# A 4-layer linear-attention encoder with experts: entry rows made on TensorE, weights folded within the first layers, the next entry moved into the layers, a fused leave

## The edit

- Entry of the first step: the two modulation rows that it needs come from one product per chain, with the condition's column broadcast as weights, so the result lies on all partitions. The gates and the other rows are computed later; the rows still go to DRAM and back, for the next steps and for the leave, after all folds.
- Weights: the biases enter through a second product with a one-row matrix; the high part is taken from PSUM by ScalarE, the low part by VectorE (it was GpSimd, from SBUF). Folds 0 and 1 come first, 2 and 3 in the first attention, 4 to 7 within the layers of the first step. The loads of weights and constants are split by layer or by use.
- Entry of later steps: its statistics, scaling and sum are called in the layers of the step before, on a second copy of x per chain, with two fused operations per tile in place of a scaling and two adds or products over both tiles.
- Leave: x times the gate row is done by GpSimd, and the division by the norm and the sum are one VectorE operation per tile. The experts' transposed tokens are scaled by ScalarE, not VectorE.
- The loop over phases is replaced by one written order per step, for all engines.

```diff
...
-SPREAD = (2, 2, 4, 8)
+SPREAD = (4, 4, 8)
...
-        fold = sb("fold", [P, 2 * LAYERS, P])
...
+        fold = flat(M[:, 6:8, :])[:, 0:2 * LAYERS * P].rearrange("p (n f) -> p n f", f=P)
+        bias = flat(M[:, :, :])[0:1, 0:LAYERS * (QKV + FF)].rearrange("p (l n) -> p l n", n=QKV + FF)
+        gates = H[0:BATCH, 3 * CH * T:3 * CH * T + 4 * D]
         sgn, lnf = gates[:, 0:2 * D], gates[:, 2 * D:4 * D]
+        unit = sb("unit", [1, P])
...
-            b.xe = sb("x" + n, [P, TILES, D + 1])
-            b.x = b.xe[:, :, 0:D]
+            b.xe = [sb(f"x{n}{k}", [P, TILES, D + 1]) for k in range(2)]
...
             sync.dma_start(c_in[:, :], cond).then_inc(s_k, 16)
-            sync.dma_start(K[:, :], consts).then_inc(s_k, 16)
-            sync.dma_start(wm[:, :], wmod).then_inc(s_wm, 16)
+            sync.dma_start(K[:, 0:C_FIRST], consts[:, 0:C_FIRST]).then_inc(s_k, 16)
+            sync.dma_start(wm[:, 0:2 * D], wmod[:, 0:2 * D]).then_inc(s_wm, 16)
+            for n, a in enumerate((ln1_s, ln1_b, ln2_s, ln2_b)):
+                sync.dma_start(par[n * LAYERS:(n + 1) * LAYERS, :], a).then_inc(s_par, 16)
+            sync.dma_start(K[:, C_FIRST:], consts[:, C_FIRST:]).then_inc(s_pos, 16)
...
             sync.wait_ge(s_modsb, MOD_STEPS)
             sync.dma_start(rows, modp[:, :]).then_inc(s_saved, 16)
             sync.wait_ge(s_saved, 16)
-            tiles_in = x_in.rearrange("b (t p) f -> p (b t) f", p=P)
-            k = CHAINS * TILES
-            first = 0
-            for n, spread in zip(SPREAD, s_spread):
-                if spread is s_spread[-1]:
-                    sync.dma_start(Xv[:, k:, :], tiles_in[:, k:, :]).then_inc(s_x, 16)
-                    sync.wait_ge(s_low, 2 * LAYERS)
-                sync.dma_start(M[:, first:first + n, :], rows[first:first + n, :].rearrange("(a s) n -> a s n", a=1)
-                               .to_broadcast([P, n, MOD])).then_inc(spread, 16)
-                first += n
+            sync.wait_ge(s_foldps, 2 * LAYERS)
+            for n in (1, 0, 2):
+                first = sum(SPREAD[:n])
+                sync.dma_start(M[:, first:first + SPREAD[n], :], rows[first:first + SPREAD[n], :]
+                               .rearrange("(a s) n -> a s n", a=1).to_broadcast([P, SPREAD[n], MOD]))\
+                    .then_inc(s_spread[n], 16)
...
+            def high(n):
+                l, k = n // 2, n % 2
+                act.wait_ge(s_foldps, n + 1)
+                w = (wqkv_hi, w1_hi)[k][:, l, :]
+                act.activation(w, fold_ps[n].ps[:, 1, 0:w.shape[-1]], ACT.Copy).then_inc(s_high, 1)
...
+            def tokensT(b, i):
+                act.wait_ge(b.s_tps.sem, b.s_tps.value(i, 2 * LAYERS + 1))
+                s = seq_of(b, i)
+                act.activation(b.xT, b.ps[:, 0, 0:T], ACT.Identity, scale=scaleT[:, s:s + 1],
+                               bias=shiftT[:, s:s + 1]).then_inc(b.s_xT.sem, 1)
...
+            def in_shift(b, i):
+                rows_there(pool, i)
+                pool.tensor_tensor(x(b, i), mod_row(b, i, 1), pos, ALU.add).then_inc(b.s_inshift.sem, 1)
...
+            def gated(b, i):
+                rows_there(pool, i)
+                pool.wait_ge(b.s_moved.sem, b.s_moved.value(i, 2 * LAYERS))
+                pool.tensor_tensor(b.z, x(b, i), mod_row(b, i, 2), ALU.mult).then_inc(b.s_mod.sem, 1)
...
+            def fold_matrix(n):
+                l, k = n // 2, n % 2
+                sc = parT[:, 2 * k * LAYERS + l:2 * k * LAYERS + l + 1]
+                sh = parT[:, (2 * k + 1) * LAYERS + l:(2 * k + 1) * LAYERS + l + 1]
+                dve.tensor_scalar(fold[:, n, 0:P - 1], base[:, 0:P - 1], sc, None, ALU.mult)
+                dve.tensor_copy(fold[:, n, P - 1:P], sh).then_inc(s_fold, 1)
...
+            def low(n):
+                l, k = n // 2, n % 2
+                dve.wait_ge(s_high, n + 1)
+                w_hi, w_lo = ((wqkv_hi, wqkv_lo), (w1_hi, w1_lo))[k]
+                dve.tensor_tensor(w_lo[:, l, :], fold_ps[n].ps[:, 1, 0:w_lo.shape[-1]], w_hi[:, l, :], ALU.subtract)\
+                    .then_inc(s_low, 1)
...
+            def first_rows(b):
+                dve.wait_ge(s_inmod, b.c + 1)
+                dve.tensor_scalar(b.y[:, 0, :], b.ps[:, 0, D:2 * D], float(D) ** 0.5, None, ALU.add).then_inc(s_factor, 1)
+                dve.wait_ge(s_pos, 16)
+                dve.tensor_tensor(x(b, 0), b.ps[:, 0:1, 0:D].to_broadcast([P, TILES, D]), pos, ALU.add)\
+                    .then_inc(b.s_inshift.sem, 1)
+            def in_scale(b, i):
+                if i == 0:
+                    dve.wait_ge(s_factor, b.c + 1)
+                    factor = b.y[:, 0, :]
+                else:
+                    rows_there(dve, i)
+                    factor = mod_flat(b, i, 0)
+                dve.wait_ge(b.s_in.sem, b.s_in.value(i, 1))
+                for t in range(TILES):
+                    last = dve.scalar_tensor_tensor(b.zi[:, t, :], x_tile(b, i, t), b.in_mv[:, t, 0:1], factor,
+                                                    ALU.subtract, ALU.mult)
+                last.then_inc(b.s_in.sem, 1)
...
+            def in_enter(b, i):
+                dve.wait_ge(b.s_in.sem, b.s_in.value(i, 2))
+                dve.wait_ge(b.s_inshift.sem, b.s_inshift.value(i, 1))
+                dve.wait_ge(b.s_inrstd.sem, b.s_inrstd.value(i, 2))
+                for t in range(TILES):
+                    last = dve.scalar_tensor_tensor(x(b, i)[:, t, :], b.zi[:, t, :], b.in_rstd[:, t:t + 1],
+                                                    x(b, i)[:, t, :], ALU.mult, ALU.add)
+                last.then_inc(b.s_in.sem, 1)
...
-            def enter(b, i, k):
-                if k == 0:
-                    dve.wait_ge(b.s_normed.sem, b.s_normed.value(i, 1))
-                    dve.tensor_tensor(b.zi[:, :, :], b.zi[:, :, :], mod_row(b, i, 0), ALU.mult).then_inc(b.s_in.sem, 1)
-                else:
-                    dve.wait_ge(b.s_in.sem, b.s_in.value(i, 1))
-                    dve.wait_ge(b.s_biased.sem, b.s_biased.value(i, 1))
-                    dve.tensor_tensor(b.x[:, :, :], b.zi[:, :, :], b.x[:, :, :], ALU.add).then_inc(b.s_moved.sem, 1)
...
-            def leave(b, i, k):
-                if k == 0:
-                    dve.wait_ge(b.s_normed.sem, b.s_normed.value(i, LAST + 1))
-                    dve.tensor_tensor(b.z[:, :, :], b.z[:, :, :], mod_row(b, i, 2), ALU.mult).then_inc(b.s_mod.sem, 1)
...
+            def leave(b, i):
+                dve.wait_ge(b.s_mod.sem, b.s_mod.value(i, 1))
+                dve.wait_ge(b.s_biased.sem, b.s_biased.value(i, LAST))
+                dve.wait_ge(b.s_rstd.sem, b.s_rstd.value(i, LAST))
+                for t in range(TILES):
+                    last = dve.scalar_tensor_tensor(b.y[:, t, :], b.z[:, t, :], b.rstd[:, t:t + 1], b.zi[:, t, :],
+                                                    ALU.mult, ALU.add)
+                last.then_inc(b.s_moved.sem, 1)
...
+            parameters()
+            fold_matrix(0)
+            in_stats(B, 0)
+            in_stats(A, 0)
+            first_rows(A)
+            in_scale(A, 0)
+            bias_plus_one(0, 1)
+            in_enter(A, 0)
...
+                masked(A, i, 1)
+                if i + 1 < STEPS:
+                    in_stats(A, i + 1)
+                divided(A, i, 1)
...
+                masked(B, i, 2)
+                if i + 1 < STEPS:
+                    in_scale(A, i + 1)
+                move(A, i, 5)
+                divided(B, i, 2)
+                if i + 1 < STEPS:
+                    in_scale(B, i + 1)
...
+            def first_rows(b):
+                pe.wait_ge(s_condT, 2)
+                pe.wait_ge(s_wm, 16)
+                mm(b.ps[:, 0, 0:2 * D], condT_root[:, b.c:b.c + 1].to_broadcast([P, P]), wm[:, 0:2 * D]).then_inc(s_inmod, 1)
...
+            def fold_weights(n):
+                l, k = n // 2, n % 2
+                b = fold_ps[n]
+                w, width, first = (wqkv[:, l, :], QKV, 0) if k == 0 else (w1[:, l, :], FF, QKV)
+                pe.wait_ge((s_wqkv, s_w1)[k][min(l, 1)], (48, 16)[k] * (1 if l == 0 else LAYERS - 1))
+                pe.wait_ge(s_bias, 64)
+                pe.wait_ge(s_const, 4)
+                if k == 0:
+                    pe.wait_ge(s_bplus, min(l, 1) + 1)
+                if n > 1:
+                    pe.wait_ge(b.s_attT.sem, b.s_attT.value(0, 1 + n // 6))
+                pe.wait_ge(s_fold, n + 1)
+                mm(b.ps[:, 1, 0:width], fold[:, n, :], w, stop=False)
+                mm(b.ps[:, 1, 0:width], unit[:, :], bias[:, l, first:first + width], start=False).then_inc(s_foldps, 1)
...
+            condition()
+            parameters()
+            first_rows(A)
+            first_rows(B)
+            first_rows(C)
+            fold_weights(0)
+            fold_weights(1)
+            modulation(0)
+            first_rows(D_)
+            transposes(A, 0, 0)
+            project_keys(A, 0, 0)
+            project_queries(A, 0, 0)
```

(184 more changed lines are left out.)

1762 lines of the change are left out of this document (909 added, 853 removed).

## The computation

```python
# 16 sequences of 256 tokens, D = 128; LAYERS 4, 16 heads of 8, FF 512, 8 experts of width 64, top 2
mod = (silu(c) @ wmod).reshape(16, 6, 1, 128)           # c: (16, 128), wmod: (128, 768)
sa, ca, ga, sb, cb, gb = (mod[:, k] for k in range(6))
ga, gb = (sign * max(abs, 0.25) of each)
h = layernorm(x) * (1 + ca) + sa
y = sqrt(128) * h + sinusoidal_pos_emb                  # the entry
for l in range(4):
    h = layernorm(y) * ln1_s[l] + ln1_b[l]
    q, k, v = h @ Wq[l] + bq[l], h @ Wk[l] + bk[l], h @ Wv[l] + bv[l]
    qp, kp = elu(q) + 1, elu(k) + 1                     # linear attention, per head
    a = (qp @ (kp.T @ v)) / (qp @ kp.sum(tokens) + 1e-6)
    y = y + a @ Wo[l] + bo[l]
    h = layernorm(y) * ln2_s[l] + ln2_b[l]
    y = y + relu(h @ W1[l] + b1[l]) @ W2[l] + b2[l]
x = x + ga * (layernorm(y) * lnf_s + lnf_b)             # the leave
h = layernorm(x) * (1 + cb) + sb                        # tokens of the experts
p = softmax(h @ router); coef = p where among the two largest, else 0
f = sum_e coef_e * ((silu(h @ G_e) * (h @ U_e)) @ Dn_e) + (silu(h @ Gs) * (h @ Us)) @ Ds
out = x + gb * f                                        # all fp32
```

## Where the time went without the edit

| what | before |
|---|---|
| time, median of 3 | 641.19 us |
| the profiled execution: time, span | 639.92 us, 638.1 us |
| PE busy | 583.4 us (91%) |
| PE weight load busy | 538.3 us (84%) |
| DVE busy | 467.9 us (73%) |
| ACT busy | 378.0 us (59%) |
| POOL busy | 265.9 us (42%) |
| chain that ended last, by engine | PE 65%, DVE 15%, ACT 10%, issue 4%, POOL 3%, DMA 2% |

### One profiled run, no edit

The page is one execution under the profiler, slowest core; times in us unless marked ns, Lnnn a source line. Parts: engine busy times, 40 slices in busy tenths (PEclk is TensorE's granted clock), DMA queues, the critical chain, the costliest instruction groups (busy, mean ns, idle before and its releaser), DMA issues.

```text
span 638.1 us, 12632 instructions
## 1 busy us (share of the span) xinstructions
PE 583.4 (91%) x4378; PEld 538.3 (84%) x4378; DVE 467.9 (73%) x1440; ACT 378.0 (59%) x1344; POOL 265.9 (42%) x414
## 2 busy tenths in 40 slices
PE   2756999998899999998899999998989999999887
PEld 1255999997799999997798999997888999998776
DVE  5774666668997656669998566668998566668784
ACT  0658556654677566664676656664576665665431
POOL 6157533445443333455543243345442343435210
PEclk9876999999999999999999999999999999999999
DMA  9803400000000000000000000000000000000000
GB/s 278 293 26 99 129 2 1 1 2 2 1 18 18 1 2 2 1 2 0 2 17 18 2 1 1 2 3 0 2 17 2 17 1 2 1 1 2 2 16 18
DMA packets 10527, 16.01 MB, mean 25 GB/s; under 512 B 848, under 2 KB 7580, under 8 KB 10208
## 3 DMA queue, kind: packets, MB, share of 16 engines
q1 hardware_dynamic: 6304, 10.02, 4.9%
q0 software_dynamic: 1008, 2.83, 1.5%
q10 hardware_dynamic: 3152, 2.36, 1.3%
HBM read 13.07 MB, written 2.14 MB: 24 GB/s over the span
## 4 chain that ended last, share of the span: by engine, by line
PE 65%; DVE 15%; ACT 10%; issue 4%; POOL 3%; DMA 2%; DVEq 1%; SPq 0%; POOLq 0%
PE psB L1313 15%; PE psD L1313 15%; PE psA L1313 15%; PE psC L1313 14%; PE psB L1349 2%; DVE xnB L895 1%; DVE H L1051 1%; PE psA L1349 1%; PE psC L1349 1%; ACT eqkB L423 1%; POOL rstdB L662 1%; DMA wm<-in_wmod 1%; ACT L431 1%; DVEq L885 1%; PE psD L1349 1%
## 5 line engine op out<-in xcount | busy, mean ns | idle before, releaser
L662 POOL TENSOR_TENSOR rstdA<-msA,neghalf 128x2 f32<-128x2 f32 x36 | 25.1, 697 | 68.8 <-ACT eqkA L423 64.9
L662 POOL TENSOR_TENSOR rstdB<-msB,neghalf 128x2 f32<-128x2 f32 x36 | 25.1, 698 | 68.6 <-ACT eqkB L423 67.2
L662 POOL TENSOR_TENSOR rstdD<-msD,neghalf 128x2 f32<-128x2 f32 x36 | 24.9, 692 | 64.6 <-ACT eqkD L423 63.4
L662 POOL TENSOR_TENSOR rstdC<-msC,neghalf 128x2 f32<-128x2 f32 x36 | 25.1, 697 | 59.9 <-ACT eqkC L423 52.2
L423 ACT ACTIVATE eqkC<-xC 128x129 f32<-128x129 f32 x64 | 19.4, 304 | 35.3 <-DVE xC L955 35.3
L423 ACT ACTIVATE eqkA<-xA 128x129 f32<-128x129 f32 x64 | 19.3, 303 | 22.0 <-DVE xA L955 22.0
L1313 PE MATMUL psC<-w,H 128*128 128x128 f32 x256 | 31.5, 276 | 0.0
L1313 PE MATMUL psB<-w,H 128*128 128x128 f32 x256 | 31.4, 276 | 0.0
L1313 PE MATMUL psD<-w,H 128*128 128x128 f32 x256 | 31.4, 276 | 0.0
L1313 PE MATMUL psA<-w,H 128*128 128x128 f32 x256 | 31.2, 275 | 0.0
L1313 PEld LDWEIGHTS psC<-w,H 128*128 128x128 f32 x256 | 30.0, 192 | 0.7 <-ACT H L444 0.7
(11 more groups left out here) (503 smaller groups left out, 2338.6 us busy)
## 6 DMA issues: line engine op xcount, KB each, us to landing
M<-modulation_rows SPq DMA_DIRECT2D x1, 2560.0 KB, 11.3
out<-X SPq DMA_DIRECT2D x16, 128.0 KB, 1.9
M<-modulation_rows SPq DMA_DIRECT2D x2, 640.0 KB, 5.1
M<-modulation_rows SPq DMA_DIRECT2D x1, 1280.0 KB, 8.8
M<-in_attn_W ACTq DMA_DIRECT2D x1, 1024.0 KB, 16.0
w<-in_attn_W POOLq DMA_DIRECT2D x1, 1024.0 KB, 11.8
X<-in_attn_x_in ACTq DMA_DIRECT2D x1, 512.0 KB, 4.7
wm<-in_wmod SPq DMA_DIRECT2D x1, 384.0 KB, 6.4
```

The lines of the kernel that those rows point to most:

```text
L662: pool.tensor_tensor(b.rstd[:, :], b.ms[:, :], neghalf[:, :], ALU.pow).then_inc(b.s_rstd.sem, 1)
```

## On the chip

Change in run time: -0.35%.

| what | before | after |
|---|---|---|
| time, median of 8 runs each | 641.27 us | 638.74 us |
| ratio to before (95% interval) | | 0.9965 (0.9954 to 0.9977) |
| profiled execution: time, span | 639.92, 638.1 us | 638.17, 636.4 us |
| PE, PE weight load busy | 583.4, 538.3 us | 596.5, 543.5 us |
| DVE, ACT, POOL busy | 467.9, 378.0, 265.9 us | 450.1, 381.3, 265.1 us |

The account below looks back on a forecast made before the run. Prediction: TensorE starved in the entry, TensorE bounding the layers, VectorE the seams. 641 - 19 (entry) + 6 (folds) - 15 (three seams) - 2 (tail) = 611 us, 8 times in 10 between 598 and 627.

Parts of the forecast that it names:

- The entry: Start of the first step: taking the modulation rows' round trip and the gates off it saves 19 us.
- the loop's opening: Entry, where the loop over all four chains starts: about 38 us instead of 57.
- counter-case: Entry work and new order delay TensorE 6 us in each step, longer prologue cancels entry gain: 645 us; slower, chance 0.05.
- The folds in the layers: First step's layers: folds 4 to 7, each now two fp32 products, fall where TensorE has no room: +6 us.
- The rest of the first step: First step behind the loop's opening: apart from the folds' +6 us, the sum held no term for it.
- The seams: Where one step leaves and the next enters: VectorE bounds; relieved, TensorE sets the pace, 5 us at each of three, -15.
- the 14 us that I had counted: Seam: estimated VectorE work removed per step, 3.5 us per chain, moved to the layers or to ScalarE and GpSimd.
- The layers: Between seams: TensorE is the bound (39.99 of 40 us), VectorE under 70% busy, so moved VectorE work has no price.
- the two possible reasons: Layers, in the counter-case: VectorE's entry work and the new static order delay moves and scalings, 6 us in each step.
- The tail: End of the last step: a serial chain that keeps all but 2 us.

## Review

### Why the prediction missed: the steps and what the runs showed in their place

The prediction was 611 us (598 to 627); measured were 638.74 us against 641.27. The direction was right, the size was wrong twelvefold, and the range missed. The sum was -19 us for the entry, +6 for weight folds within the layers, -15 for three seams and -2 for the tail.

**The main cause.** What the change won at the seams it gave back in the layers, so that only the first step's gain was left. Call "layers" the time from chain A's first residual sum of a step to its eighth and last, and "seam" the time from there to its first sum of the next step, in which chains leave through the experts and the next ones enter. A step of four sequences takes nearly the same before and after (145.6 and 145.7 us before, 145.8 and 146.2 after, for the second and third). The seam between steps became 2.4 us shorter, net of work that only changed sides (55.3 to 51.6 us, with 1.3 us less TensorE work in it), and the layers became 2.5 us longer (90.4 to 94.2 us, with 1.3 us more). The net gain of 2.5 us is about what was left of the entry's head start when the first step ended: chain C's last sum of that step came 2.0 us earlier.

**The entry, forecast at -19 us.** The prediction read that the loop over all four chains opens late because of the modulation rows' trip to DRAM and back, the arithmetic of the gates, and the centring of C and D behind A's and B's attention. That was right as far as it went: the trip and the gates stand no more ahead of A's and B's attention, C and D are centred by its end, and A's first residual sum came 11.9 us earlier (37.3 us against 49.3). The step that failed is the loop's opening, put at 38 us: it came at 47.4, against 57.05 before, so -9.6. The sum counted the gates and six of eight folds as gone and put nothing for the zeroed means and low parts of the weights, which it named only in its counter-case. Gates, fold matrices and means had only been moved behind A's and B's attention, on the same VectorE and still ahead of the opening. The chain of the kernel after shows it, between B's sum and the two scalings that TensorE waits 6.3 us for, and then up to D's low part at 47.02, with which the loop opens:

```profile
39.03 0.68 DVE w_lo L930
39.71 0.60 DVE rowmean L974
...
40.55 0.69 DVE b_all L978
...
43.22 0.42 DVE H L959
...
44.32 0.29 DVE M L916
44.61 0.06 DVE M L917
44.67 0.33 DVE xnA L1039
```

With those scalings called ahead of that work the wait halved (3.1 us), but one of 6.8 us opened for the low part behind it, the loop opened at 50.6 us, and the kernel took 642.0 us. In the kernel after TensorE was busy for 1.50 of the 7.6 us from 37.3 on; its granted clock was 0.50 from 44.9 to 47.4 us (the lower level, 1.2 GHz) and had a mean of 0.70 in the first 2 us of the loop.

**The folds in the layers, forecast at +6 us.** Mechanism right, size near: with the products of the last four folds cut to 8 columns the kernel took 634.0 us, 4.7 us less.

**The rest of the first step, put at nothing.** From the head start of 9.6 us at the opening, with a seam gain of 2.4 to come, 2.0 are left. Of the 10 us between, the folds are 4.7 and the layers' usual loss 2.5. Most of the other 3 us lie between A's second and third sums of the first step: even with those fold products cut, this stretch held 2.5 to 2.9 us more than its counted TensorE work, and 0.9 before. Which of the calls that only the first step has causes it, no run isolates; this stays open.

**The seams, forecast at -15 us.** The step that failed is that VectorE sets the seam's pace, read from its 19.42 busy us in 20. Leaving the next entry's VectorE operations out of the old kernel's seams took its busy time there from 52.2 to 47.0 us, and the kernel took 641.4 us, the same. The whole change took VectorE's busy time in a seam down to 40.6 us, by 11.6 of the 14 us that I had counted, and the seam gained 2.4 us. The Trainium skill ("Perfetto Trace Analysis", section "Identifying the Most-Contended Engine") says that the engine of highest occupancy is the most contended and the one to optimise first; here the measurement differs, and it decides: an engine 94% busy, relieved of 5.2 us, gave nothing.

Nearly all of the 2.4 us hangs on one part, the leave as one operation per tile. With the leave put back to three VectorE operations in the new kernel, its seams rose from 51.7 to 53.9 us and it took 647.4 us, 8.7 more; without it the rest of the change would have been 1% slower than before. Put alone into the old kernel it took only 0.4 us from a seam, 638.8 us in all, and there it ended earlier after a chain's last sum for one chain of four, as VectorE's written order held its place. Whether it pays in the new kernel as a shorter chain or as 2.7 us less VectorE work ahead of awaited calls isn't separated, nor which other part lets it pay: the new order, the absent entry, or the token scaling on ScalarE. I had counted 5 us per seam where 2.4 were to be had.

**The layers, forecast to keep their time.** The step that TensorE alone bounds the layers, so that VectorE work moved there is free, failed. TensorE's row is 39.99 of 40 us busy before, but its records, each counted at its spacing in a tight row of its kind, come to 85.2 us of the third step's 90.4; there was slack to lose, and after it is 86.5 of 94.2. The same section of the Trainium skill's "Perfetto Trace Analysis" says that matmul busy time is a poor measure for TensorE and that the busy share of weight loads is better; this case agrees: by the count the share of work fell from 94% to 92%, the weight loads' share from 96% to 94% (86.95 of 90.4 us, 88.66 of 94.2), and the matmul row stood at 99% and 98%:

```profile
343.00:433.40 90.40, 89.56 (x748) 86.95 (x748) 58.78 (x163) 58.32 (x224) 38.24 (x55) 1.00 0.02 4
```

```profile
339.70:433.90 94.20, 92.34 (x758) 88.66 (x757) 67.95 (x193) 58.87 (x227) 45.92 (x67) 1.00 0.02 4
```

I had named the two possible reasons as one, load and order. They come apart: with the entry's VectorE work in the layers cut to 8 columns (2.6 us less busy per step) the kernel took 638.5 us, no change; with the old order of calls put back in most of the layers it took 634.6 us, 4.1 us less, and each later stretch of layers 1.6 to 1.8 us less. So the order is the larger part of the 2.5 us. One thing that it did is in the traces: 7 of the 28 scalings of a step's layers fell beside a GpSimd addition and took 0.78 to 0.95 us in place of 0.42, and none with the old order; that this is the cause isn't shown. The last 0.9 us per step, in the calls that I didn't put back or in the entry's load (0.7 at most, as the fourth step has no entry and its layers take 93.5 us), is not settled.

**The tail, forecast at -2 us.** From A's last sum of the last step to C's it fell from 55.6 to 53.7 us: right. It is the fused leave again; undone, it is 55.7.

**The strongest counter-case** said that VectorE's entry work and the new order delay what TensorE waits for in the layers, 6 us in each step, while a longer VectorE prologue gives back the entry's gain. The order and, in part, the prologue were right, with 2.5 us per step in place of 6; the entry work was not. I gave a slower kernel a chance of 1 in 20; the mechanism deserved more weight in the central case.

### What to carry to other kernels

Before you price work moved off a busy engine, ask whether anyone waits for that engine's calls in that stretch: here 5 us of VectorE's busy time in a seam were worth nothing, and a leave that was 0.7 us shorter per sequence (1.33 us as three operations, 0.6 as one) was worth 2.2 us per seam in the new kernel and 0.4 in the old, where the written order kept its place. Work taken off the start of an engine's written order is only gone if it falls behind the first call that the bound engine awaits. When a rewrite mixes structure with a new static order, cut both traces at the same instruction of every step: a table of stretch lengths shows at once what is gained, what is given back and where, and which half to undo.

### What the runs showed of the hardware that I had not expected

- Narrowing a VectorE operation saves far less than its share of columns: 8 in place of 128 took 286 ns against 342 (scaling of an SBUF tile with two per-partition operands), and 16 in place of 256 took 165 to 172 ns against 420 (a sum). Cutting four kinds of them to a sixteenth took 1.6 us of 52.2 from a seam. To test an engine's load, leave the instruction out.
- The same fp32 sum of 128x256 in the experts' last step takes VectorE 419 ns when it stands alone and 949 ns at 344.6 us in the kernel after, while GpSimd runs additions of 128x256 at the same time; in the same operation before, with GpSimd at its powers of 128x2, it took 420. Seven of 28 scalings of a step's layers were lengthened in the same way.

```profile
344.59 0.95 DVE L1194 TENSOR_TENSOR X<-guD,attD 128x256 f32<-128x256 f32 x1
```

```profile
344.42 0.84 POOL L774 TENSOR_TENSOR xB<-xB,b_all 128x256 f32<-128x256 f32 x1 [0.40 <-DVE xnB L1039]
345.21 0.92 POOL L774 TENSOR_TENSOR xD<-xD,bo_all 128x256 f32<-128x256 f32 x1
```
